# First layer of the 128-row expert tiles by unsplit fp32 products on a Trainium2 core

## What was changed

For the seven tiles of 128 rows the first layer multiplies the loaded fp32 weights `w1s` by an fp32 copy `xf` of the transposed rows, one matmul in place of three. The high and low parts of W1 and the low part of x are not made there. `xf` lies in free space behind the second attention's early weights. TensorE now waits for the weight load itself, the load of tile j's W1 waits until TensorE has finished the first layer of tile j-2 (it waited for the low part of tile j-2 before), and GpSimd's blanking of four tiles waits for TensorE's first layer instead of the last low part. The second layer is as before.

```diff
+    single = lambda j: isinstance(j, int) and j >= FIRST
+    xf = early.spare[:, 0:2 * DK * P].rearrange("p (q k t) -> p q k t", q=2, k=DK)
...
     def high_x(act, j, q):
         wait(act, s_tr, j + 1)
+        if single(j):
+            nc.scalar.copy(xf[:, q], ps_x[:, q, :, 0:P]).then_inc(s_xh, 1)
+            return
...
             if n == ROUTED - 2:
-                pool.wait_ge(s_w1l, unit(J - 1) + 1)
+                pool.wait_ge(s_m1, MP * (J - 1))
                 early.blank(nc)
...
                 e = expert(sp, j, False)
-                wait(sp, s_w1l, unit(j) - 1)
+                if single(j - 2) if static else False:
+                    sp.wait_ge(s_m1, MP * (j - 1))
+                else:
+                    wait(sp, s_w1l, unit(j) - 1)
                 load_w1(e, unit(j), 1 - q)
...
-                    wait(pe, s_w1l, 1 if common else unit(j) + 1)
-                    wait(pe, s_xlo, j + 1)
+                    if single(j):
+                        pe.wait_ge(s_w1d[wq], arrived(unit(j), wq))
+                        pe.wait_ge(s_xh, j + 1)
+                    else:
+                        wait(pe, s_w1l, 1 if common else unit(j) + 1)
+                        wait(pe, s_xlo, j + 1)
...
-                                last = product(nc, o, (first(w1h, wq, k, MG * mp + i), first(w1l, wq, k, MG * mp + i)),
-                                               (xh[:, q, k, 0:n], xl[:, q, k, 0:n]), k == 0, k == DK - 1)
+                                if single(j):
+                                    last = nc.tensor.matmul(o, first(w1s, wq, k, MG * mp + i), xf[:, q, k, :], start=k == 0, stop=k == DK - 1)
+                                else:
+                                    last = product(nc, o, (first(w1h, wq, k, MG * mp + i), first(w1l, wq, k, MG * mp + i)),
+                                                   (xh[:, q, k, 0:n], xl[:, q, k, 0:n]), k == 0, k == DK - 1)
...
-                        high_w1(act, unit(j + 1), q)
+                        if not single(j + 1):
+                            high_w1(act, unit(j + 1), q)
                     high_x(act, j + 1, 1 - q)
...
-                        low_w1(dve, unit(j + 1), q)
+                        if not single(j + 1):
+                            low_w1(dve, unit(j + 1), q)
...
-                    low_x(dve, j + 1, 1 - q)
+                    if single(j + 1):
+                        last.then_inc(s_xlo, 1)
+                    else:
+                        low_x(dve, j + 1, 1 - q)
```

More of the change, by code:

```diff
@@ L2342, in step @@
                         for dst, col in ((token, TOKEN), (gate, GATE)):
-                            nc.vector.tensor_copy(dst[:, n, rows] if static else dst[:, bass.ds(n, 1), :].rearrange("p n a -> p (n a)"),
-                                                  xin[:, 1 - q, rows, col])
-                    low_x(dve, j + 1, 1 - q)
+                            last = nc.vector.tensor_copy(dst[:, n, rows] if static else dst[:, bass.ds(n, 1), :].rearrange("p n a -> p (n a)"),
+                                                         xin[:, 1 - q, rows, col])
+                    if single(j + 1):
+                        last.then_inc(s_xlo, 1)
+                    else:
+                        low_x(dve, j + 1, 1 - q)
                 if not static or 0 <= j < J:
@@ L2451, in __init__ @@
             at += n
+        self.spare = space[:, at:]
     def semaphores(self, sem):
@@ L2461, in scratch @@
         g.row = self.row = sb("row", [P, NB, L.cols], FR)
+        self.head0, self.mask = sb("head0", [1, P]), sb("mask", [P, L.hp])
         self.vbd, self.kbd = sb("vbd", [P, NB, sum(L.win)]), sb("kbd", [P, L.groups, NB, L.n_g])
-        self.head0, self.mask = sb("head0", [1, P]), sb("mask", [P, L.hp])
         self.first = L.segments[0][1]
```

## The program it belongs to

```python
out = jax.nn.silu(xf @ Ws1 + bs1) @ Ws2 + bs2
for e in range(E):
    h = jax.nn.silu(xf @ We1[e] + be1[e]) @ We2[e] + be2[e]
    w = jnp.sum(tg * (ti == e), axis=-1)
    out = out + w[:, None] * h
```

## Where the time went without the edit

| | |
|---|---|
| median of 3 runs | 876.22 us (875.86 to 878.96) |
| span of the profiled execution | 875.5 us (its own time is not listed apart) |
| TensorE matmul busy | 810.5 us, 93% |
| VectorE busy | 662.6 us, 76% |
| ScalarE busy | 477.3 us, 55% |
| GpSimd busy | 250.0 us, 29% |
| DMA | 111.72 MB, mean 128 GB/s |
| the seven tiles of 128 rows | about 518 to 583 us from the span's start |

### Profiler output for the unedited kernel

The page is one execution under the profiler, slowest core; times in us unless marked ns, Lnnn a source line. Parts: engine busy times, 40 slices in busy tenths (PEclk is TensorE's granted clock), DMA queues, the critical chain, the costliest instruction groups (busy, mean ns, idle before and its releaser), DMA issues. The chain is left out here.

```text
span 875.5 us, 17727 instructions
## 1 busy us (share of the span) xinstructions
PE 810.5 (93%) x6055; PEld 754.5 (86%) x6055; DVE 662.6 (76%) x1357; ACT 477.3 (55%) x1006; POOL 250.0 (29%) x212
## 2 busy tenths in 40 slices
PE   8999999996979999999999999996899779989877
PEld 6888999996579999999999999985888646989867
DVE  3897999996675457888888888977888678766647
ACT  3653323333465566777787777753455452645644
POOL 8412232231005620234323233340122102513530
PEclk9999999999899999999999999998999988999999
DMA  8980000000304257677776777723000051533334
GB/s 300 307 218 1 1 0 1 0 1 16 141 4 138 96 177 300 232 222 221 217 220 217 225 230 247 253 25 96 1 1 1 0 206 56 156 103 107 112 99 155
DMA packets 55794, 111.72 MB, mean 128 GB/s; under 512 B 8306, under 2 KB 41684, under 8 KB 48948
## 3 DMA queue, kind: packets, MB, share of 16 engines
q1 hardware_dynamic: 44148, 93.29, 32.1%
q0 software_dynamic: 9408, 15.53, 7.2%
q10 hardware_dynamic: 2176, 2.10, 0.8%
HBM read 82.19 MB, written 28.70 MB: 127 GB/s over the span
## 5 line engine op out<-in xcount | busy, mean ns | idle before, releaser
L143 PE MATMUL e_ps_h<-e_xh,e_w1h 128*128 128x256 f32 (+1 forms) x496 | 142.3, 287 | 5.4 <-issue 5.4
L144 PE MATMUL e_ps_h<-e_xl,e_w1h 128*128 128x256 f32 (+1 forms) x496 | 139.7, 282 | 0.0
L145 PE MATMUL e_ps_h<-e_xh,e_w1l 128*128 128x256 f32 (+1 forms) x496 | 139.3, 281 | 0.0
L2169 POOL DMA_INDIRECT accumulated<-m_yo,m_token x39 | 76.3, 1957 | 194.0 <-ACT m_yo L2309 167.8
L143 PE MATMUL e_ps_o<-e_w2h,e_hh 128*128 128x256 f32 x440 | 122.4, 278 | 0.0
L145 PE MATMUL e_ps_o<-e_w2h,e_hl 128*128 128x256 f32 x440 | 122.0, 277 | 0.0
L144 PE MATMUL e_ps_o<-e_w2l,e_hh 128*128 128x256 f32 x440 | 122.0, 277 | 0.0
L2289 ACT ACTIVATE e_hf<-e_ps_h,e_b1s 128x256 f32<-128x256 f32 (+1 forms) x248 | 98.1, 447 | 43.4 <-PE e_ps_h L145 43.1
L1064 POOL TENSOR_TENSOR at_pr<-at_pr,at_inv 128x1168 f32<-128x1168 f32 (+2 forms) x48 | 58.7, 1237 | 199.8 <-DVE at_inv L901 199.8
L143 PEld LDWEIGHTS e_ps_h<-e_xh,e_w1h 128*128 128x128 f32 x496 | 95.5, 193 | 5.6 <-issue 5.6
L144 PEld LDWEIGHTS e_ps_h<-e_xl,e_w1h 128*128 128x128 f32 x496 | 95.6, 193 | 0.0
(11 more groups left out here) (428 smaller groups left out, 2280.7 us busy)
## 6 DMA issues: line engine op xcount, KB each, us to landing
e_w1s<-in_m_w SPq DMA_DIRECT2D x24, 1024.0 KB, 4.9
e_w2s<-in_m_w SPq DMA_DIRECT2D x24, 1024.0 KB, 7.1
slots_in<-zero SPq DMA_DIRECT2D x20, 258.0 KB, 9.1
e_xin<-slots_in SPq DMA_DIRECT2D x16, 258.0 KB, 4.8
last_slots_in<-zero SPq DMA_DIRECT2D x14, 258.0 KB, 8.3
d_xin<-last_slots_in SPq DMA_DIRECT2D x10, 258.0 KB, 2.9
d_results<-last_results SPq DMA_DIRECT2D x10, 256.0 KB, 4.9
as_wk<-in_a_wk SPq DMA_DIRECT2D x2, 1024.0 KB, 9.2
```

Source lines behind the costliest of these rows:

```text
L143: nc.tensor.matmul(out, lh, rh, start=start, stop=False)
L144: nc.tensor.matmul(out, lh, rl, start=False, stop=False)
L145: return nc.tensor.matmul(out, ll, rh, start=False, stop=stop)
L2169: nc.gpsimd.indirect_dma_start(out=g.acc, out_offset=bass.IndirectOffsetOnAxis(ap=token[:, n, a:a + 1], axis=0), in_=yo[:, q, a, :], in_of ...
```

## A guess before measuring

TensorE was the limit in the 128-row tiles, with DMA transfers and the indirect-store chain holding back the gain: 3.6 us (two tiles) + 2.4 us (four) = 6.0 us, so 876.2 becomes 870.2 us, range 865.0 to 874.5.

## Timing with the edit

The kernel now needs 0.61% more time.

The kernel became slower: 882.67 us against 877.22 us (medians of 20 runs each; the 876.22 us given before is that of the first three), a ratio of 1.0061 with a 95% interval of 1.0040 to 1.0082, about 5 us. The profiled executions have spans of 882.8 us after and 875.5 us before.

What follows compares the result with a forecast made beforehand.

Steps and rivals of the forecast that it cites:

- The unsplit product: First layer of the 128-row tiles: one fp32 matmul, about 0.23 us, replaces three totalling 0.34 us; 1.8 us a tile.
- spends DMA time early: W1 load issued at 514.12 us would now wait for a first layer ending near 522; no separate size given.
- The period of 7.7 to 7.8 us: 128-row tiles: cannot go far below 7.7 us; four under load go from 8.4 to 7.8, gaining about 0.6 each.
- a DMA share of 92%: 128-row tiles: DMA busy 92% of 8.40 us, so a tile's transfers need about 7.7 us.
- a chain of stores of 8.6 us: 128-row tiles: indirect stores have a period of 2.37 + 6.25 = 8.6 us beside loads; VectorE's result writes wait.
- the stores set the tail: Last of the seven 128-row tiles: little gain there, because the indirect stores set the tail.
- the 6.0 us forecast: Whole kernel: 3.6 us from the first two 128-row tiles plus 2.4 us from four under load.
- four tiles of 7.8 us: Four 128-row tiles under load: each goes from 8.4 to 7.8 us, about 0.6 us gained each.
- a small loss in the tail: Last 128-row tile: little of the gain counted, as the stores set the tail; no size given.
- The way to a slower end: 128-row tiles: late loads make TensorE and W2 casts wait in turn; 9 us a tile, 3 us more, 879 us.
- The chance of 0.04 for a slower kernel: Whole kernel: slower given 0.04, against 0.68 for faster by over 0.5% and 0.28 for within 0.5%.

## Afterwards

### Why the prediction was wrong

The main cause. The change makes SyncE wait, before it issues the W1 load of a tile, for TensorE to finish the first layer two tiles back. The load of that tile's rows x comes next in the same queue. TensorE starts each step with the transposes of exactly those rows. So in four steps TensorE waited for a 129 KB load that was issued only when the step before had ended its first layer, behind 1 MB of weights. The trace gives the loop: W1 issued at 546.17 us, x at 546.55, transposes at 551.23, the first layer from 551.50 to 555.24, the next W1 at 555.42: 9.25 us for a step in which TensorE had 6.75 us of work; over the stage 11.2 us of waits for x. The first layer that stood behind those transposes did not need this x: it works on the tile before, whose W1 had been issued at 536.20 us; only the order of the program put it behind the transposes (another order there was not run). With the x load alone moved ahead of that wait the kernel took 871.6 us instead of 882.7, 0.9937 of the kernel before (0.9906 to 0.9968). With the W2 load moved ahead instead it took 881.8 us, and with both ahead 871.7 us. With two more W1 buffers, so that the loads came in time in their old order, it took 866.7 us (0.9892, 0.9848 to 0.9935).

Point by point:

- The unsplit product was forecast at 0.23 us in place of 0.34 us, 1.8 us a tile. Right in kind and in size: a product costs 0.22 us (a record starts every 0.112 us), and a tile in which TensorE never waits fell from 8.33 us (the window below, of the kernel before) to 6.53 us (with both loads ahead of the wait), 1.8 us a tile, 12.6 us over seven. (In the changed kernel itself TensorE was busy for only 8.9 us less over the stage, part of the work there running at a lower clock.) The Trainium skill, "FP8 and Floating Point Precision", section "TensorE Precision Notes", has true FP32 as four passes through the array; four passes of 128 columns at 2.4 GHz would be 0.213 us if each takes a column a cycle, an estimate, and the trace has 0.22 us.

```profile
545.78:554.11 8.33, 8.33 (x78) 8.33 (x76) 7.47 (x12) 6.61 (x16) 2.37 (x1) 1.00 0.84 275
```

- The step that failed: the late W1 load was priced only as "spends DMA time early", and no term of the sum stood for a wait. W1 itself does land in time. The forecast did not ask what stands behind W1 in the queue and who consumes that. In the trace before, TensorE never waits for x in this stage, so the load of x looked free; it was free only because it was issued at 553.6 us for transposes at 562.4 us. In the changed kernel it cost 11.2 us of TensorE's waits. The two rows of the kernel before:

```profile
553.62 0.43 SPq L2192 DMA_DIRECT2D e_xin<-slots_in  x1
...
562.38 0.38 PE L2229 MATMUL e_ps_x<-ident,e_xin 128*128 128x128 f32 x2
```

- The period of 7.7 to 7.8 us, from a DMA share of 92% and a chain of stores of 8.6 us, was not what bound. In the changed kernel DMA was less busy (0.74) at a longer period (9.46 us), which no limit of bandwidth gives, and until 568 us GpSimd waited for results and not for stores. As a floor 7.7 us was also too high: with both x and W2 loaded ahead of the wait, TensorE ran five tiles at 6.5 us each at a DMA share of 0.95, 6.2 us of DMA a tile. The 92% was read from one window of 8.40 us, in which 319 GB/s moved 2.7 MB; those five tiles took 2.1 MB each. That window held more than one tile's transfers, and its neighbour had a share of 0.84.
- The store chain was a true limit in the wrong place. TensorE may run tiles ahead of the last stored result, so the chain does not stretch each tile; it holds back the writes of the last results. With both loads ahead the stores started 8.5 and 11.0 us apart while TensorE's tiles were 6.5 us apart; VectorE waited 14.5 us for stores, and the stage became 6.4 us shorter where TensorE alone was spared 12.6. That the stores set the tail, as the forecast had it, is what the trace shows there. The total is close to the 6.0 us forecast (0.9931 and 0.9937 measured with both loads and with x alone ahead, which is 6.1 and 5.5 us), but by luck: the forecast had four tiles of 7.8 us and a small loss in the tail, the run had tiles of 6.5 us and a large one.
- The way to a slower end that the forecast named, each late load making TensorE and the W2 casts wait in turn, came true in its first half, with first layers 9.3 to 10.9 us apart where it had 9, though by the load of x and not by that of W1. The chance of 0.04 for a slower kernel was far too low. The second half, the wait of VectorE for W2, was 20.4 us long and harmless at first: with the W2 load alone moved ahead these waits vanished and the time stayed at 1.0060 (1.0031 to 1.0089).
- A smaller cost on top: the granted clock in the stage was 1.00 before and 0.97 after. It fell once, to 0.71 over 5.8 us, a mix of the 2.4 and the 1.2 GHz level, behind gaps of 3.2, 2.5 and 2.7 us; the first layer there took 5.14 us instead of 3.74, 1.4 us more. With both loads ahead of the wait the clock stayed at 1.00 as long as TensorE had no gaps, and the first layers took 3.74 us. With W2 alone ahead, where TensorE's waits for x stayed, it fell twice, to 0.70 and 0.71 over 5.7 us each; with four W1 buffers, where the longest gap was 1.3 us, it was 1.00 over the whole stage. That the gaps lowered the clock fits all of these, but was not tested by itself. The two windows, of the kernel after and of the run with both loads ahead:

```profile
560.69:566.50 5.81, 5.81 (x38) 5.81 (x38) 1.88 (x2) 3.18 (x10) 0.00 (x0) 0.71 0.53 171
```

```profile
540.00:564.20 24.20, 24.18 (x215) 23.99 (x214) 14.65 (x23) 14.01 (x43) 6.30 (x3) 1.00 0.82 287
```

Why x lands so late: the trace has it at 4.9 us from issue to landing, as long as the 1 MB of W1 ahead of it (4.9 us), though it is an eighth of its size. The Trainium skill, "DMA: Bandwidth & Descriptors", section "Queues, rings and completion order", says that each DMA engine takes the descriptors of one issuing engine's queue in ring order. The traces agree: issued 7.6 us behind the last load of weights, a load of x took 2.2 us (in the kernel with x alone ahead) and 2.5 us (with both ahead). A small load behind a large one pays for the large one. How much of TensorE's waits comes from this and how much from the late issue was not separated, as x was moved ahead of both the wait and W1.

What stays open: the median loss is 5.4 us and the profiled stage shows 3.5 us; with one profile for each kernel, and clocks that differ before the stage, the rest cannot be assigned. The change also swaps the order of two small scratch buffers, which the diff above leaves out; every run here with the unsplit product has that swap, so it does not explain the differences among them.

### What to carry to other kernels

When a change makes one load wait for something later, list every transfer behind it in the same queue and ask who consumes each; the smallest may be the one that the busiest engine needs first. Issue the loads that don't depend on the new wait ahead of it: here this one move of order turned 1.0061 into 0.9937. A large wait in the profile is no proof of a cause: 20.4 us of VectorE's waits were worth nothing to remove, 11.2 us of TensorE's were worth about 11 us. And a busy share read from one short window gives no floor for a period: 7.7 us a tile was read from it here, and five tiles ran at 6.5 us each.

### What the runs showed of the hardware

An indirect store of 128 rows is far slower beside weight loads. The timeline of GpSimd of the kernel after, its last stores; the bracket is how long the next one waited for the landing of the one before:

```profile
568.33 1.71 POOL L2174 DMA_INDIRECT accumulated<-m_yo,m_token  x1 [8.94 <-ACT m_yo L2325]
580.12 2.26 POOL L2174 DMA_INDIRECT accumulated<-m_yo,m_token  x1 [10.08 <-DMA accumulated<-m_yo,m_token]
585.25 1.80 POOL L2174 DMA_INDIRECT accumulated<-m_yo,m_token  x1 [2.88 <-DMA accumulated<-m_yo,m_token]
...
596.01 1.56 POOL L2174 DMA_INDIRECT accumulated<-m_yo,m_token  x1 [2.94 <-DMA accumulated<-m_yo,m_token]
```

The store issued at 568.33 us, beside 3 MB of weights issued between 566.49 and 569.5 us, let the next one start 11.8 us later; without loads beside them the distance is 5.1 or 4.5 us. That the late wait, by bunching the loads, lengthens this chain is not shown: with both loads ahead of the wait one distance was 11.0 us too.

A split matmul (fp32r) gains nothing from having 128 columns instead of 256: in the kernel before, those of the first layer (128 columns) start every 0.111 us and those of the second (256 columns) every 0.113 us. So three split products of 128 columns take 0.33 us, and one unsplit product of 128 columns 0.22 us.
